# Attention in a fused kernel: weighted groups between score pairs, side work and transfers in another order

## The diff under test

TensorE: in a step that has maxima and side work of kind v, qk, quads or out, the order becomes first score pair, first maxima pair, weighted group, second score pair, second maxima pair, side work. Other steps keep their order. SyncE: the stacks of a batch are filled tile by tile, each tile once its old scores are done, and the maxima rows of the first half are sent after two of four stacks. VectorE: the statistics of an output move from step 3, one tile each, to steps 5 and 6. ScalarE: source split, normalizing and target split move from steps 2, 3, 4 to 3, 4, 5. The front has `x` in four loads instead of three, another order of loads, statistics, normalizing, splits and stack DMAs, and the projections of batch 1 three steps later.

```diff
+        X_PARTS = (range(CC), range(CC, 2 * CC), range(2 * CC, 4 * CC), range(4 * CC, TILES))
...
-        SRC_AT, NORM_AT, TGT_AT, K_HI_AT, Q_HI_AT = 2, 3, 4, 7, 9
-        K_FIRST = (1, 0)
+        SRC_AT, NORM_AT, TGT_AT, K_HI_AT, Q_HI_AT = 3, 4, 5, 7, 9
+        K_FIRST, STATS_AT = (1, 0), (5, 6)
...
-            if h in QK_AT and b + 2 < B:
-                return "qk", b + 2, *QK_AT[h]
+            later = 3 if b < 0 else 0
+            if h - later in QK_AT and b + 2 < B:
+                return "qk", b + 2, *QK_AT[h - later]
...
-            def stack_heads(b, g):
+            def stack_heads(b, tl):
                 if b >= 2:
-                    sp.wait_ge(score_full, PAIRS_BATCH * (b - 2) + 16 * (g + 1))
-                    stack_masks(b, g)
-                for tl in (2 * g, 2 * g + 1):
-                    for n in K_FIRST:
-                        stack_rows(sp, b, n, tl)
+                    sp.wait_ge(score_full, PAIRS_BATCH * (b - 2) + 8 * (tl + 1))
+                for n in K_FIRST:
+                    stack_rows(sp, b, n, tl)
+                if b >= 2 and tl % 2:
+                    stack_masks(b, tl // 2)
...
-            for g in range(2):
-                stack_masks(0, g)
+            stack_masks(0, 0)
+            stack_rows(sp, 0, 0, 0)
             load_ctx(1)
-            for tl in range(TC):
+            stack_masks(0, 1)
+            for tl in range(1, TC):
                 stack_rows(sp, 0, 0, tl)
...
-                place_maxima(b + 1, 0)
-                if b + 2 < B:
-                    for g in range(2):
-                        stack_heads(b + 2, g)
+                for tl in range(TC):
+                    if tl == (0 if b < 0 or b + 2 == B else 2):
+                        place_maxima(b + 1, 0)
+                    if b + 2 < B:
+                        stack_heads(b + 2, tl)
                 place_maxima(b + 1, 1)
...
             high_w(1)
+            act.wait_ge(const_ready, 3)
+            deviations(X_PARTS[0])
+            normalize(0)
             split_src(0)
-            act.wait_ge(const_ready, 3)
-            deviations(range(CC))
-            normalize(0)
             split_tgt(0)
             high_w(0)
+            deviations(X_PARTS[1])
...
-            for n in K_FIRST:
-                split_qk(0, n)
-            for tl in range(TC):
+            split_qk(0, 1)
+            stack_rows(act, 0, 1, 0)
+            split_qk(0, 0)
+            for tl in (1, 2):
                 stack_rows(act, 0, 1, tl)
-            deviations(range(CC, 2 * CC))
             split_src(1)
             normalize(1)
             split_tgt(1)
+            stack_rows(act, 0, 1, 3)
             deviations(range(2 * CC, TILES))
...
+            inverse_deviations(1, X_PARTS[1])
+            norms(2, X_PARTS[2])
             dve.wait_ge(small_landed, 16 * 5)
             for oc in range(CC):
                 take_qk(0, 1, oc)
...
                     take_out(extra[1])
-                    statistics(extra[1])
+                    if extra[1] == B - 1:
+                        statistics(B - 1, range(CC * (B - 1), TILES))
+                b, h = divmod(step, HEADS)
+                if 0 < b < B and h in STATS_AT:
+                    t = CC * (b - 1) + STATS_AT.index(h)
+                    statistics(b - 1, range(t, t + 1))
...
+                extra = extra_of(step) or ("none",)
+                spread = has_maxima(step) and has_scores(step - 1) and extra[0] in ("v", "qk", "quads", "out")
                 if has_scores(step):
                     scores(step, 0)
-                for i in range(2):
-                    if has_maxima(step):
-                        maxima_scores(step + LEAD, i)
-                if has_scores(step):
+                if has_maxima(step):
+                    maxima_scores(step + LEAD, 0)
+                if spread:
+                    weighted(step - 1)
                     scores(step, 1)
-                if has_scores(step - 1):
+                if has_maxima(step):
+                    maxima_scores(step + LEAD, 1)
+                if has_scores(step) and not spread:
+                    scores(step, 1)
+                if has_scores(step - 1) and not spread:
                     weighted(step - 1)
```

More of the change, by code:

```diff
@@ L126, in attention @@
         pv_ps = ctx.enter_context(nc.psum_tensor("a_pv_ps", [P, T], F32))
-        x_landed = [sem(f"x_landed{n}") for n in range(3)]
+        x_landed = [sem(f"x_landed{n}") for n in range(len(X_PARTS))]
         w_landed = [sem(f"w_landed{n}") for n in range(3)]
@@ L253, in place_maxima, with load_x @@
                         sp.dma_start(dst.bitcast(F32), src.bitcast(F32)).then_inc(nmax_placed[g], 16)
-            sp.dma_start(residual[:, 0:CC, :], x_tiles[:, 0:CC, :]).then_inc(x_landed[0], 16)
+            def load_x(n):
+                tiles = slice(X_PARTS[n].start, X_PARTS[n].stop)
+                sp.dma_start(residual[:, tiles, :], x_tiles[:, tiles, :]).then_inc(x_landed[n], 16)
+            load_x(0)
             load_ctx(0)
+            load_x(1)
             sp.dma_start(mask_raw, a["mask"].rearrange("b (tc t) -> (b tc) t", t=P)).then_inc(small_landed, 16)
@@ L261, in _ @@
             sp.dma_start(mask_cols[:, :], a["mask_cols"]).then_inc(small_landed, 16)
-            sp.dma_start(residual[:, CC:2 * CC, :], x_tiles[:, CC:2 * CC, :]).then_inc(x_landed[1], 16)
-            sp.dma_start(residual[:, 2 * CC:, :], x_tiles[:, 2 * CC:, :]).then_inc(x_landed[2], 16)
+            load_x(2)
+            load_x(3)
             sp.wait_ge(mask_done, 6)
@@ L405, in _ @@
                         split_tgt(b + 2)
-                    if h == K_HI_AT:
+                    if h == K_HI_AT + 3 * (b < 0):
                         split_qk(b + 2, 1)
-                    if h == Q_HI_AT:
+                    if h == Q_HI_AT + 3 * (b < 0):
                         split_qk(b + 2, 0)
@@ L478, in take_out, with statistics @@
                 dve.tensor_tensor(tiles, unit_banks(("out", b)), tiles, ALU.add).then_inc(taken, 1)
-            def statistics(b):
+            def statistics(b, tiles):
                 dve.wait_ge(taken, place["out", b] + 1)
-                for t in range(CC * b, CC * (b + 1)):
+                for t in tiles:
                     dve.bn_stats(next_stats[:, t, :], residual[:, t, :]).then_inc(next_stats_done, 1)
@@ L494, in low_w @@
                 dve.tensor_tensor(w_lo[:, n, :, :], w_raw[:, n, :, :], w_hi[:, n, :, :].bitcast(F32), ALU.subtract).then_inc(w_lo_done, 1)
-            norms(0, range(CC))
+            norms(0, X_PARTS[0])
+            inverse_deviations(0, X_PARTS[0])
             low_w(1)
-            inverse_deviations(0, range(CC))
+            norms(1, X_PARTS[1])
             low_w(0)
@@ L512, in _ @@
                 take_v(0, half)
-            norms(1, range(CC, 2 * CC))
-            inverse_deviations(1, range(CC, 2 * CC))
-            norms(2, range(2 * CC, TILES))
+            norms(3, X_PARTS[3])
             inverse_deviations(2, range(2 * CC, TILES))
@@ L661, in _ @@
                     pe.wait_ge(ones_placed, 4 * 16)
+                extra = extra_of(step) or ("none",)
+                spread = has_maxima(step) and has_scores(step - 1) and extra[0] in ("v", "qk", "quads", "out")
                 if has_scores(step):
                     scores(step, 0)
-                for i in range(2):
-                    if has_maxima(step):
-                        maxima_scores(step + LEAD, i)
-                if has_scores(step):
+                if has_maxima(step):
+                    maxima_scores(step + LEAD, 0)
+                if spread:
+                    weighted(step - 1)
                     scores(step, 1)
-                if has_scores(step - 1):
+                if has_maxima(step):
[3 more added lines that the diff above has]
+                if has_scores(step - 1) and not spread:
                     weighted(step - 1)
-                extra = extra_of(step) or ("none",)
                 if extra[0] == "v":
```

## The computation

```python
x = x + xattn(_layernorm(x), ctx, mask, mask, Wq, bq, Wk, bk, Wv, bv)     # x: 8 x 256 x 512
x = x + ffn(_layernorm(x), ...)
x = x + long_conv(_layernorm(x), ...)
x = x + routed_experts(_layernorm(x), ...)

def xattn(target, source, target_mask, source_mask, ...):   # 16 heads of 16 channels, T = S = 512
    q, k, v = Wq @ target + bq, Wk @ source + bk, Wv @ source + bv
    dot = q.T @ k / sqrt(16)                                # per batch and head
    mask = target_mask[:, :, :, None] * source_mask[:, :, None, :]
    dot = mask * dot - (1 - mask) * 1e6
    return (softmax(dot) * mask) @ v
```

## The kernel as it stood

| | |
|---|---|
| median of 3 runs | 2147.77 us (2141.62 to 2151.17) |
| profiled execution, its own time | 2140.49 us |
| its span | 2138.8 us, mean granted TensorE clock 0.953 |
| busy, whole span | PE 90%, PEld 67%, DVE 51%, ACT 36%, POOL 21% |
| 270 to 279 us of the span | PE 8.19 of 9.00 us, DVE 6.39, ACT 5.08, granted clock 1.00 |
| 284 to 288 us | PE 4.00 of 4.00 us, DVE 1.56, ACT 2.48, granted clock 0.50 |
| 300 to 400 us | PE 88.21 of 100.00 us, DVE 80.10, ACT 69.19, granted clock 0.98 |

### One profiled run, no edit

One profiled execution on the slowest core, in us unless ns is written; L12 is line 12 of the kernel. 1 busy time (PEld: TensorE's weight loads), 2 busy tenths in 40 slices (PEclk: granted clock), 3 DMA queues, 4 the chain that ended last, 5 costly groups with the idle time before them and its releaser, 6 DMA issues. The chain is left out here.

```text
span 2138.8 us, 28012 instructions
## 1 busy us (share of the span) xinstructions
PE 1930.5 (90%) x10181; PEld 1443.1 (67%) x10182; DVE 1092.9 (51%) x1634; ACT 775.6 (36%) x1332; POOL 443.8 (21%) x381
## 2 busy tenths in 40 slices
PE   2788888888689999999997999996799999999996
PEld 1333333332368888888886888885589998899775
DVE  4877877887232323323236655556444444444442
ACT  2367666666521212212113333331333323333331
POOL 3122222200000000000005777771120211220211
PEclk7799999999889999999997999997899999999998
DMA  6333333320110000100016889883352423542431
GB/s 194 62 67 62 63 72 66 75 54 12 60 59 0 28 32 0 59 0 0 20 39 170 226 243 240 246 229 113 120 140 80 110 80 122 147 132 74 120 94 20
DMA packets 90722, 199.49 MB, mean 93 GB/s; under 512 B 16632, under 2 KB 26968, under 8 KB 90616
## 3 DMA queue, kind: packets, MB, share of 16 engines
q1 hardware_dynamic: 80072, 176.88, 29.6%
q0 software_dynamic: 8960, 18.89, 4.6%
q10 hardware_dynamic: 1584, 2.36, 0.5%
HBM read 151.14 MB, written 23.33 MB: 82 GB/s over the span
## 5 line engine op out<-in xcount | busy, mean ns | idle before, releaser
L360 ACT ACTIVATE a_weights<-a_score_ps 128x512 f32<-128x512 f32 x468 | 254.1, 595 | 160.0 <-PE a_score_ps L615 151.5
L445 DVE TENSOR_REDUCE a_maxima<-a_ring 128x2 f32<-128x1024 f32 x256 | 300.4, 1218 | 21.9 <-PE a_ring L587 21.8
L1623 PE MATMUL c_y<-c_toeplitz,c_kv_hi 128*128 128x512 f32 (+2 forms) x768 | 215.1, 361 | 0.7 <-ACT c_v_t L1419 0.7
L964 DVE TENSOR_TENSOR f_inter<-f_silu,f_gu_ps 128x512 f32<-128x512 f32 x64 | 44.0, 688 | 320.4 <-ACT f_silu L880 320.4
L2064 DVE TENSOR_TENSOR e_inter<-e_silu,e_unit 128x320 f32<-128x320 f32 (+1 forms) x88 | 50.9, 578 | 259.6 <-PE e_unit L2127 238.7
L880 ACT ACTIVATE f_silu<-f_gu_ps 128x512 f32<-128x512 f32 x64 | 38.3, 598 | 378.6 <-PE f_gu_ps L1006 378.6
L1987 POOL DMA_INDIRECT out<-e_y,r_add_rows x40 | 64.8, 1619 | 499.7 <-DVE e_y L2081 490.8
L2127 PE MATMUL e_unit<-e_x_hi,e_gu_hi 128*128 (+1 forms) x704 | 157.7, 346 | 7.9 <-issue 6.9
L1623 PEld LDWEIGHTS c_y<-c_toeplitz,c_kv_hi 128*128 128x128 f32 x768 | 136.4, 191 | 34.6 <-DVE c_prod L1533 12.6
L2127 PE MATMUL e_unit<-e_x_lo,e_gu_hi 128*128 (+1 forms) x704 | 157.5, 345 | 0.0
L2127 PE MATMUL e_unit<-e_x_hi,e_gu_lo 128*128 (+1 forms) x704 | 157.4, 345 | 0.0
(11 more groups left out here) (273 smaller groups left out, 3584.3 us busy)
## 6 DMA issues: line engine op xcount, KB each, us to landing
r_raw<-in_experts SPq DMA_DIRECT2D x64, 768.0 KB, 4.3
r_raw<-in_ctx_heads SPq DMA_DIRECT2D x128, 256.0 KB, 5.3
c_toeplitz<-k_split SPq DMA_DIRECT2D x32, 512.0 KB, 7.9
f_raw<-in_ffn SPq DMA_DIRECT2D x16, 768.0 KB, 7.0
a_ctx_raw<-in_ctx SPq DMA_DIRECT2D x8, 512.0 KB, 3.3
a_stack0q<-a_qk_hi SPq DMA_DIRECT2D x64, 64.0 KB, 2.3
a_stack1k<-a_qk_hi SPq DMA_DIRECT2D x64, 64.0 KB, 2.3
a_stack1q<-a_qk_hi SPq DMA_DIRECT2D x64, 64.0 KB, 2.3
```

What stands on the lines that cost most here:

```text
L360: act.activation(weights[:, step % 2, 2 * u + half, :], score_ps[:, (2 * pair + half) % BANKS, :], ACT.Exp, scale=SCALE).then_inc(exp_done, 1)
L445: dve.tensor_reduce(maxima[:, h // 8, :, h % 8 // 2, tc], unit_banks(("max", m, i)), AX.X, ALU.max).then_inc(taken, 1)
L964: dve.tensor_tensor(inter[:, par, :], silu[:, par, :], gu_ps[:, bank(g, t, m), 1, :], ALU.mult).then_inc(mult_done, 1)
L1623: pe.matmul(y[:, mc * P:T], products[:, h % 2, mc, cols], toeplitz[:, slot, part, 0:T - mc * P], start=(mc == k == 0), stop=False)
```

## Forecast, written ahead of the run

TensorE sets the pace in attention but stands still where VectorE has not emptied a bank of the two-unit ring. 12 + 6 + 5 + 3 + 6 - 5 = 27 us off 2147.8 gives 2121, stated as 2122 us, range 2104 to 2139.

## Measured

The kernel now needs 1.3% less time.

The changed kernel takes 2119.36 us (median of 4 runs, 2119.07 to 2123.93) against 2148.03 us: a ratio of 0.9874, 95% interval 0.9845 to 0.9902. The profiled executions have spans of 2138.8 and 2117.5 us. Attention ends, by its last turned quads, at 557.92 us before and at 534.63 us after: 23.3 us earlier. The rest takes 1580.9 and 1582.9 us.

What follows compares the result with a forecast made beforehand.

Steps and rivals of the forecast that it cites:

- The quads step: Step of a batch that turns quads: of TensorE's 18.4 us of waits on that copy, 12 us go.
- Slow clock regained: Weighted group behind the wait in the step that turns quads: six places regain about 1 us each, 6 us.
- Waits on the projection copy: TensorE's 6.9 us of waits on this copy: three of four lie behind a step now spread, 5 us saved.
- Statistics moved: The 1.29 us of statistics leave the step in which VectorE is late: 3 us saved for all batches.
- The front: Before attention, TensorE waits up to 12.3 us for the first reduction; moved DMA issues and four earlier tiles save 6 us.
- Exponentials: ScalarE starts them later as the second score pair comes later: 10.1 us of waits may grow by 5 us.
- Maxima rows late in every batch: ScalarE and rows sent after two stacks late, 4 us in each of seven batches: near 2150 us; chance of slower 0.05.

## Review

### Why the prediction came out right in its time, and where its sum was wrong

The main cause of the gain is the new order on TensorE in steps with side work. By itself it took the kernel from about 2146 to 2118.1 us (ratio 0.9868), and with it alone undone the changed kernel took 2139.4 us instead of 2119.4. It does two things. It puts a weighted group of 1.0 us where TensorE waited for VectorE to empty a bank, and it delays ScalarE's source split by 0.7 us, so that GpSimd's subtraction no longer starts just ahead of VectorE's small multiply. With the order alone TensorE's idle time in attention fell from 67.1 to 46.5 us, and its busy time for the same matmuls by 8.6 us, as the clock was higher. The forecast of 2122 us met the measured 2119.4, but that is in part luck: large terms were missing from its sum, and they cancelled.

- **The quads step, 12 us.** The forecast had the small multiply held up by GpSimd's source subtraction. Right, and of the right size: in five batches the multiply took 2.10 us, after the change always 0.19, and the waits on that copy fell from 18.4 to 5.0 us. In the kernel before it starts 0.30 us after GpSimd's subtraction (279.67 + 2.35 us) and ends at 282.07 us, 0.05 us after it. The Trainium skill, SBUF — State Buffer, section Summary: rules for kernel authors, says that when a VectorE instruction has two SBUF inputs while a GpSimd instruction reads SBUF, the second one to issue is blocked until the first finishes. The multiply reads two SBUF tensors and issued second, and its times agree. That the later source split was needed for it is wrong: with the splits put back one step the multiply stayed at 0.19 us and the time moved by 4 us within overlapping intervals. Either the order or the later split is enough. The later split alone gave 17 us in the kernel before and the order alone 28, so the two gains don't add.
- **Slow clock regained, 6 us.** Right where it was looked for, but lost again in another place, so the term failed in the sum. Before, TensorE ran at 1.2 GHz behind four of the five 2.6 us waits of the quads step, and after it behind none there. But four slow stretches now stand behind waits of 2.73 to 3.08 us for the maxima rows at the head of a batch. In the five stretches of steps 12 to 20, 28 to 36 and so on to 84, busy time fell only from 133.4 to 132.3 us; with the maxima rows sent ahead of all four stacks in every batch it was 125.0, and with the new order alone in the kernel before 125.4.
- **Waits on the projection copy, 5 us.** Right in the waits, from 6.9 to 1.5 us, but not in the time. The six stretches of steps 4 to 12 of a batch, in which most of them lie, took 181.7 us before and 180.3 after: a new wait on ScalarE, told below, stands in each. The waits on the value copy, not counted, went from 5.2 to 0.4.
- **Statistics moved, 3 us.** Not settled: no run moved them alone. The waits on the output copy grew from 3.3 to 5.4 us, but they did so with the order alone too, where the statistics stayed.
- **The front, 6 us.** 4.3 measured: the first maxima are turned at 73.05 us instead of 77.34. Over all runs it was 73.05 to 74.59 us with the new front and 77.27 to 78.29 with the old. VectorE's first reduction starts at 46.2 us instead of 49.7, as it still waits 10.5 us for ScalarE's deviations.
- **Exponentials, a loss of 5 us.** Wrong in its sign: these waits fell from 10.7 to 5.3 us, and the order is the reason, since with it undone they were 15.3. With the order alone they were 6.5. A wait that the forecast didn't have came instead: the weighted group of step 5, now early in the step, needs ScalarE's copy of the last quad, about 1.05 us in each of six batches, 6.3 in all. The order is not the whole cause. By itself it had this wait once, 0.6 us, and the changed kernel with the splits back at their old steps had 3.6 us in six; which other part of the change makes the rest is open.
- **Maxima rows late in every batch, 28 us, named as the way to the other side.** It happened, and nearly at that size: seven waits, 14.8 us in all, and with the slow clock behind them a loss of 21.6 us in six batches against the changed kernel with the rows sent ahead of the stacks (2109.9 us). It didn't eat the gain, because two things stood against it. One is that the order gave more than was counted: alone it ends attention 29.2 us earlier. The other was left out of the sum altogether: before, the rows of step 104 stood in SyncE's queue behind the last stack, a wait of 4.65 us with a slow clock behind it; that stretch gained 7.8 us, and 8.6 are lost again when the rows are sent first in every batch.

So sending the rows after two stacks costs 21.6 us in six batches to save 8.6 in one. The changed kernel is no faster than the kernel before with the order alone (2119.4 and 2118.1 us), and 9.4 us slower than it is itself with the rows first.

### What to carry to other kernels

When a short vector instruction takes ten times its usual length, look for a GpSimd instruction that ends with it; then ask which engine's order decides which of the two starts first, as a small shift may settle it: here the multiply went from 0.30 us behind the start of the subtraction to 0.34 us ahead of it. In a queue that one engine issues, a small transfer with a near deadline goes ahead of large ones with a far one, and the last round, where the side work that gave slack is missing, has to be read by itself. After a change of order, go through each wait for the steps where the moved work now comes earlier than its input.

### What the runs showed of the hardware that was not expected

TensorE's granted clock fell behind short waits. With the order undone, the weighted group behind a wait of 1.17 us took 1.64 to 1.87 us for 8 matmuls instead of 1.07 in three batches, and the granted clock was 0.54 to 0.62 over these groups; behind the same wait in other batches it stayed at 1.00. In the kernel before, such groups took 1.68 to 1.94 us behind four of five waits of 2.6 us. Timeline of TensorE with the order undone, 228 to 233 us:

```profile
231.38 0.50 PE L632 MATMUL a_score_ps<-a_stack0q,a_stack0k 52*128 52x512 f32 x2 [1.17 <-ACT a_weights L369]
231.81 1.73 PE L647 MATMUL a_pv_ps<-a_weights,a_values 128*32 128x512 f32 x8
```

No run here tells why some such waits cost clock and others not.

SyncE takes about 0.62 us to issue one stack DMA (four in 2.48 us). In the changed kernel the 24 DMAs of two stacks hold its queue from 301.16 to 317.12 us, and four mask DMAs until 318.52. The maxima rows, turned at 311.12 us, are issued behind them from 318.56 to 320.98 us, and TensorE runs on at 322.29. So it is the queue, far more than the transfer, that makes the rows late.
